# Local attention on tiles of eight rows by sixteen queries, an uneven split of tap sets, and an exponential's bias made by ScalarE

**Profile.** One profiled execution on the slowest core, in us unless ns is written; L12 is line 12 of the kernel. 1 busy time (PEld: TensorE's weight loads), 2 busy tenths in 40 slices (PEclk: granted clock), 3 DMA queues, 4 the chain that ended last, 5 costly groups with the idle time before them and its releaser, 6 DMA issues. The chain is left out here.

```text
span 17402.5 us, 328700 instructions
## 1 busy us (share of the span) xinstructions
PE 12215.3 (70%) x123156; PEld 8679.4 (50%) x123156; DVE 10625.9 (61%) x18618; ACT 5074.4 (29%) x9372; POOL 7572.8 (44%) x7580
## 2 busy tenths in 40 slices
PE   2323231644455228889888888886999999999987
PEld 1000000311111105777777777774588888888866
DVE  3666666566666643887877877785244444444444
ACT  0000000000000002444444444442255555555542
POOL 3777777677777732555555555552000000000000
PEclk8666665877777659999999999998999999999999
DMA  5334333433333332333333333333100000000010
GB/s 151 103 103 124 103 103 103 128 105 105 109 103 104 105 96 87 81 82 81 81 82 79 81 81 81 82 80 89 55 3 3 3 3 3 3 3 3 3 31 21
DMA packets 654345, 1238.62 MB, mean 71 GB/s; under 512 B 334002, under 2 KB 373810, under 8 KB 649196
## 3 DMA queue, kind: packets, MB, share of 16 engines
q0 software_dynamic: 360960, 994.30, 20.5%
q1 hardware_dynamic: 244480, 206.85, 4.0%
q10 hardware_dynamic: 47488, 17.32, 0.4%
HBM read 1135.97 MB, written 117.63 MB: 72 GB/s over the span
## 5 line engine op out<-in xcount | busy, mean ns | idle before, releaser
L1429 DVE TENSOR_REDUCE at_ntop<-at_p_s 128x1 f32<-128x1024 f32 x2060 | 2521.4, 1224 | 2919.3 <-PE at_p_s L1235 2811.1
L1249 PE MATMUL at_p_mix<-at_mixw,at_prob 128*128 128x128 f32 x32768 | 4140.0, 280 | 0.0
L1249 PEld LDWEIGHTS at_p_mix<-at_mixw,at_prob 128*128 128x128 f32 x32768 | 3997.3, 195 | 247.1 <-issue 17.6
L1378 ACT ACTIVATE at_att<-at_p_mix 128x512 f32<-128x512 f32 x4096 | 2412.8, 596 | 3966.2 <-PE at_p_mix L1249 3966.1
L1193 POOL DMA_INDIRECT at_G<-tab_b,at_idx x2368 | 2592.2, 1095 | 721.7 <-issue 721.7
L453 POOL DMA_INDIRECT db_G<-tab_b,db_idx x2368 | 2361.2, 997 | 779.2 <-issue 721.0
L1235 PE MATMUL at_p_s<-at_ksb,at_qt_h 128*128 128x512 f16 x8240 | 2182.1, 388 | 578.7 <-ACT at_prob L1367 522.9
L1367 ACT ACTIVATE at_prob<-at_p_s,at_bias 128x1024 f32<-128x1024 f32 x2060 | 2285.7, 1110 | 968.5 <-DVE at_bias L1430 968.1
L453 POOL DMA_INDIRECT da_G<-tab_a,da_idx x2176 | 2193.1, 1008 | 703.8 <-issue 663.4
L1275 PEld LDWEIGHTS at_p_net<-at_att,at_vsb 128*64 128x64 f32 x65536 | 2008.7, 140 | 322.4 <-issue 322.3
L1275 PE MATMUL at_p_net<-at_att,at_vsb 128*64 128x64 f32 x65536 | 2114.3, 225 | 0.0
(11 more groups left out here) (245 smaller groups left out, 12137.4 us busy)
## 6 DMA issues: line engine op xcount, KB each, us to landing
at_tapw<-in_l_tap_b POOLq DMA_DIRECT2D x320, 160.0 KB
db_G<-tab_b,db_idx POOLq DMA_INDIRECT x2368, 2.8
at_G<-tab_b,at_idx POOLq DMA_INDIRECT x2368
da_G<-tab_a,da_idx POOLq DMA_INDIRECT x2176, 2.8
at_tapw<-in_l_tap_b POOLq DMA_DIRECT2D x192, 128.0 KB
tab_b<-fimg SPq DMA_DIRECT2D x16, 1089.0 KB
xh<-gn_xout SPq DMA_DIRECT2D x8, 2048.0 KB, 6.3
v<-qkv_vs SPq DMA_DIRECT2D x16, 1024.0 KB, 4.6
```

The lines of the kernel that those rows point to most:

```text
L1249: last = nc.tensor.matmul(p_mix[:, m % MIXB, t, :], prob[:, j % 2, keys:keys + PT], mixw[:, j % 2, keys // CH, :, :].rearrange("p h q -> p ...
L1378: nc.scalar.activation(att[:, j, m * MB:(m + 1) * MB, :, :].rearrange("p t h q -> p (t h q)"), p_mix[:, m % MIXB, :, :].rearrange("p t k - ...
L1429: step.link(nc.vector.tensor_reduce(ntop[:, parity, c:c + 1], p_s[:, c % 2, :], AX.X, ALU.max, negate=True))
```

**Starting point.**

| what | us |
|---|---|
| median of 3 runs | 17396.09 (17387.83 to 17399.43) |
| profiled execution, its own time | 17404.14 |
| its span in the trace | 17402.5 |
| TensorE matmul busy | 12215.3 (70%) |
| VectorE busy | 10625.9 (61%) |
| GpSimd busy | 7572.8 (44%) |
| ScalarE busy | 5074.4 (29%) |
| DMA_INDIRECT of the patches beside image 0's attention, GpSimd busy | 2592.2 (2368 of them) |

**Reference program.**

```python
def _L2_conv_ref(x, ...):            # layer 2, on image x of 128 channels, 64x64 pixels
    q, k, v = ...                    # 8 heads, 16 wide; v: 64 wide
    att = jnp.einsum('bhnd,bhdm->bhnm', q, k) * SCALE
    att = jnp.einsum('bhnm,gh->bgnm', att, w_th1) + b_th1[None, :, None, None]
    att = jax.nn.softmax(att, axis=-1)
    att = jnp.einsum('bhnm,gh->bgnm', att, w_th2) + b_th2[None, :, None, None]
    net = jnp.einsum('bhnm,bhmd->bhnd', att, v)
    ...
    return _conv1x1(jax.nn.relu(net), w_proj, b_proj)

def _L3_conv_ref(x, w1, w2, w3):     # layer 3: local attention, 7x7 window
    x1 = conv1x1(x, w1)
    x2 = conv1x1(x, w2)
    x3 = conv1x1(x, w3)
    win_k = local_windows(x2, KH, KW)
    sim = jnp.einsum('nchw,knchw->nhwk', x1, win_k)
    attn = jax.nn.softmax(sim, axis=-1)
    win_v = local_windows(x3, KH, KW)
    out = jnp.einsum('knchw,nhwk->nchw', win_v, attn)
    return out
...
x = x + _L0_conv_ref(_gn(x), ...)    # deformable convolutions, 25 and 49 taps in its last stage
x = x + _L1_conv_ref(_gn(x), ...)
x = x + _L2_conv_ref(_gn(x), ...)
x = x + _L3_conv_ref(_gn(x), L3_conv_w1, L3_conv_w2, L3_conv_w3)
```

**Change tried.** Three parts. (1) Layer 3's attention takes tiles of eight rows by sixteen queries; the keys of a tile are 15 rows of 22, 330 in all, in three chunks of five rows (110 keys). A tile has one matrix of scores, three transposes and three products, its scores are made two tiles ahead, and x comes in and goes out in bands of eight rows through four slots. The stage that makes keys and values now makes the keys in 20 chunks of 497 columns and then the values per tile, 64 times three chunks. (2) Beside image 0's attention the eight sets of taps of a group go three, one, one and three to its four blocks, in place of two to each. (3) In the attention of both images, ScalarE adds the bias to a chunk's negated maximum, and VectorE's work per block on the mixing weights is rewritten: two small operations fewer and one large product with other operands.

```diff
-        wz = r.sb("wz", [P, NCH, HEADS])
+        head_w = r.sb("head_w", [P, HEADS, QB])
+        share = r.sb("share", [P, NCH])
...
+            SETS_OF = ((0, 1, 2), (3,), (4,), (5, 6, 7))
...
             def exps(n, parity, c):
+                act.wait_ge(chunk_top, NCH * n + c + 1)
+                nc.scalar.activation(bias[:, parity, c:c + 1], ntop[:, parity, c:c + 1], ACT.Identity,
+                                     bias=b1s[:, 0:1]).then_inc(bias_ready, 1)
                 act.wait_ge(bias_ready, NCH * n + c + 1)
                 nc.scalar.activation(prob[:, parity, c * CH:(c + 1) * CH], p_s[:, c % 2, :], ACT.Exp,
                                      bias=bias[:, parity, c:c + 1], accum_out=zs[:, parity, c:c + 1]).then_inc(exp_done, 1)
...
...
             def top(n, parity, c, step):
                 dve.wait_ge(s_done, NCH * n + c + 1)
-                step.link(nc.vector.tensor_reduce(ntop[:, parity, c:c + 1], p_s[:, c % 2, :], AX.X, ALU.max, negate=True))
-                nc.vector.tensor_tensor(bias[:, parity, c:c + 1], ntop[:, parity, c:c + 1], b1s[:, 0:1],
-                                        ALU.add).then_inc(bias_ready, 1)
-            def row_top(parity, step):
+                nc.vector.tensor_reduce(ntop[:, parity, c:c + 1], p_s[:, c % 2, :], AX.X, ALU.max,
+                                        negate=True).then_inc(chunk_top, 1)
+            def row_top(n, parity, step):
+                dve.wait_ge(chunk_top, NCH * n + NCH)
...
                 dve.wait_ge(exp_done, NCH * (n + 1))
-                step.link(nc.vector.tensor_scalar(fac[:, :], fac[:, :], PROB_FLOOR, 0.0, ALU.subtract, ALU.max))
                 step.link(nc.vector.tensor_tensor(z[:, :], fac[:, :], zs[:, parity, :], ALU.mult))
                 step.link(nc.vector.tensor_reduce(zt[:, :], z[:, :], AX.X, ALU.add))
                 step.link(nc.vector.reciprocal(zt[:, :], zt[:, :]))
-                step.link(nc.vector.scalar_tensor_tensor(wz[:, :, :], fac[:, :].unsqueeze(2).to_broadcast([P, NCH, HEADS]),
-                                                         zt[:, 0:1], w2[:, :].unsqueeze(1).to_broadcast([P, NCH, HEADS]),
-                                                         ALU.mult, ALU.mult))
-                shape = [P, NCH, HEADS, QB]
-                nc.vector.tensor_tensor(mixw[:, parity, :, :, :], own_query[:, :, :].unsqueeze(1).to_broadcast(shape),
-                                        wz[:, :, :].unsqueeze(3).to_broadcast(shape), ALU.mult).then_inc(mixw_ready, 1)
+                step.link(nc.vector.tensor_scalar(share[:, :], fac[:, :], PROB_FLOOR, zt[:, 0:1], ALU.subtract, ALU.mult))
+                table = head_w[:, :, :].rearrange("p h q -> p (h q)").unsqueeze(1).to_broadcast([P, NCH, P])
+                nc.vector.tensor_tensor(mixw[:, parity, :, :, :].rearrange("p c h q -> p c (h q)"), table,
+                                        share[:, :].unsqueeze(2).to_broadcast([P, NCH, P]), ALU.mult).then_inc(mixw_ready, 1)
...
+            step.link(nc.vector.tensor_tensor(head_w[:, :, :], own_query[:, :, :],
+                                              w2[:, :].unsqueeze(2).to_broadcast([P, HEADS, QB]), ALU.mult))
...
-                        a = 2 * (half * NJ + j)
+                        sets = [8 * half + k for k in SETS_OF[j]] if side else []
                         top(n + 1, (j + 1) % 2, 2, step)
                         if side:
-                            weigh(i, a, step)
-                            join_corners(a, step)
+                            weigh(i, sets[0], step)
+                            join_corners(sets[0], step)
                         top(n + 1, (j + 1) % 2, 3, step)
-                        row_top((j + 1) % 2, step)
+                        row_top(n + 1, (j + 1) % 2, step)
                         if j == 0:
                             dve.wait_ge(q_loaded, 16 * grp + 16)
                         queries(qg[:, j * QB:(j + 1) * QB], (j + 1) % 2, step)
                         if side:
-                            sum_taps(i, a, step)
+                            sum_taps(i, sets[0], step)
                         if j == 1 and not first:
                             rectify(grp - 1, step)
-                        if side:
-                            weigh(i, a + 1, step)
+                        if side and len(sets) > 1:
+                            weigh(i, sets[1], step)
+                            join_corners(sets[1], step)
                         top(n + 2, j % 2, 0, step)
                         weights(n + 1, (j + 1) % 2, step)
-                        if side:
-                            join_corners(a + 1, step)
-                            sum_taps(i, a + 1, step)
+                        if side and len(sets) > 1:
+                            sum_taps(i, sets[1], step)
+                            weigh(i, sets[2], step)
+                            join_corners(sets[2], step)
                         top(n + 2, j % 2, 1, step)
+                        if side and len(sets) > 1:
+                            sum_taps(i, sets[2], step)
...
-    CROWS = 7
-    CW = CROWS * WP
-    NCHUNK = B * WP // CROWS
-    KR = 2 + 2 * R
-    KEYS = KR * WP
-    TILES = B * NT
+    QH, QW = 8, 16
+    KW = QW + 2 * R
+    KC = 3
+    CROWS = 5
+    KROWS = KC * CROWS
+    CK = CROWS * KW
+    KEYS = KROWS * KW
+    ACROSS = HW // QW
+    BAND = QH * HW
+    BANDS = N // BAND
+    IN_IMAGE = ACROSS * BANDS
+    TILES = B * IN_IMAGE
+    COLS = 497
+    NCOL = 20
+    TOTAL = COLS * NCOL
+    SLOTS = 4
...
+    def window(img, at, rows, cols):
+        part = img[:, at:at + rows * WP] if isinstance(at, int) else img[:, bass.ds(at, rows * WP)]
+        return part.rearrange("p (h w) -> p h w", w=WP)[:, :, 0:cols]
...
+                    for s in range(2):
+                        t = 2 * i + s
+                        act.wait_ge(x3_done, t + 1)
+                        act.sem_inc(waited_act, 1)
+                        nc.scalar.activation(win[:, s, :, :], window(xp, corner(t), KROWS, KW), ACT.Copy).then_inc(win_ready, 1)
...
+                pe.sem_inc(x3_done, 2)
+                pe.wait_ge(loaded, 32)
+                pe.wait_ge(img_loaded, 16 * B)
+                with pe.Fori(0, NCOL // 2) as i:
                     for s in range(2):
                         k = 2 * i + s
-                        act.wait_ge(done, k + 1)
-                        act.sem_inc(waited_act, 1)
-                        nc.scalar.activation(win[:, s, :], xp[:, bass.ds(k * CW, CW)], ACT.Copy).then_inc(win_ready, 1)
-                        act.wait_ge(done, k + 3)
-                        act.sem_inc(waited_act, 1)
-                        nc.scalar.activation(x2[:, bass.ds(k * CW, CW)], p_2[:, s, 0:CW], ACT.Copy).then_inc(x2_copied, 1)
-            @block.tensor
-            def _(pe):
-                pe.sem_inc(done, 2)
-                pe.wait_ge(loaded, 32)
-                with pe.Fori(0, NCHUNK // 2) as i:
+                        pe.wait_ge(x2_copied, k + 1)
+                        nc.tensor.matmul(p_2[:, s, 0:COLS], w23[:, 0, :], xp[:, bass.ds(k * COLS, COLS)],
+                                         start=True, stop=True).then_inc(x2_done, 1)
+                with pe.Fori(0, TILES // 2) as i:
+                    for s in range(2):
+                        t = 2 * i + s
+                        pe.wait_ge(win_ready, t + 1)
+                        pe.wait_ge(x3_copied, t + 1)
+                        for c in range(KC):
+                            last = nc.tensor.matmul(p_3[:, s, c, :],
+                                                    win[:, s, c * CROWS:(c + 1) * CROWS, :].rearrange("p h w -> p (h w)"),
+                                                    w23[:, 1, :], start=True, stop=True)
+                        last.then_inc(x3_done, 1)
...
+                        dve.wait_ge(x2_done, k + 1)
+                        nc.vector.tensor_scalar(x2[:, bass.ds(k * COLS, COLS)], p_2[:, s, 0:COLS], 1.0, None,
+                                                ALU.mult).then_inc(x2_copied, 1)
+                with dve.Fori(0, TILES // 2) as i:
                     for s in range(2):
-                        k = 2 * i + s
-                        dve.wait_ge(done, k + 3)
-                        nc.vector.tensor_scalar(x3[:, bass.ds(k * CROWS, CROWS), :], p_3[:, s, 0:CROWS, :], 1.0, None,
+                        t = 2 * i + s
+                        dve.wait_ge(x3_done, t + 3)
+                        nc.vector.tensor_scalar(x3[:, bass.ds(t * KC, KC), :], p_3[:, s, 0:KC, :], 1.0, None,
                                                 ALU.mult).then_inc(x3_copied, 1)
...
-            p_s = r.ps("p_s", [P, 2, 2, 512])
-            p_t = r.ps("p_t", [WP, KR, P])
-            p_o = r.ps("p_o", [P, 4, P])
+            p_s = r.ps("p_s", [P, 2, 512])
+            p_t = r.ps("p_t", [CK, KC, 512])
+            p_o = r.ps("p_o", [P, 512])
+            p_f = r.ps("p_f", [P, 512])
...
```

(127 more changed lines are left out.)

52 lines of the change are left out of this document (24 added, 28 removed).

**Effect.** Faster: a run takes 1.8% less time than it did.

The changed kernel takes 17083.68 us (median of 4 runs, 17072.48 to 17094.06), the kernel before 17391.96 us in the same comparison: 308 us less, ratio 0.9823, 95% interval 0.9806 to 0.984. The profiled execution spans 17070.8 us, 331.7 less than before; it was the shortest of the four runs of the changed kernel.

What follows compares the result with a forecast made beforehand. Image 0's attention was taken as bound by TensorE and VectorE in turn, image 1's by TensorE, layer 3 by a loop of dependent steps. 385 + 120 - 12 = 493 us less gave 16,900 us, between 16,680 and 17,120.

Steps and rivals of the forecast that it cites:

- Image 0's attention, predicted 385 us less: Image 0's attention, bound by TensorE and VectorE in turn: uneven sets and less VectorE work save 1.5 us in each of 256 blocks.
- a block at 18.5 us after the change: Image 0's attention: a block goes from 20.0 to 18.5 us, not the 17.4 us if all fitted, as gathering limits it.
- the ideal: Image 0's attention: if VectorE's load fitted TensorE's long blocks, a block would take about 17.4 us, 660 us less over 256.
- VectorE's trim: Image 0's attention: VectorE's own work falls by about 0.9 us per block, four bias adds and one small product.
- Layer 3, predicted 108 us less: Layer 3: tiles go from 5.0 to 3.1 us, 120 us less over 64, against 12 us more for keys and values.
- Making keys and values: Layer 3's stage making keys and values: 78 us before and some 90 after, 12 us more.
- Image 1's attention, predicted unchanged: Image 1's attention, without taps: it stays as it is, TensorE being full at 985 us busy of 1000.
- The slower end: Image 0's attention: three gathered sets starve VectorE, delaying maxima and TensorE; 256 us more there, 17,545 us in all; slower 0.03.

**Why the prediction was right in direction and range, and wrong in its terms.**

The prediction was 493 us less, 16,900 us, in a range of 16,680 to 17,120; measured were 308 us less, 17,084 us. Two of its terms were off in opposite directions. That the time fell into the range was in part luck: with the 131 us that image 0's attention really gave, layer 3 at the predicted 108 us and image 1's attention unchanged, it would have been about 17,150 us.

**The main cause of the measured outcome.** The largest part is layer 3: 172 us of the 332 by which the profiled execution got shorter (515.4 to 343.5 us). It takes both the smaller tile and the scores two tiles ahead. The smaller tile halves TensorE's work per tile, from 4.47 us to 2.25 us, both at a granted clock of 1.00. But with the small tile alone, scores one tile ahead, layer 3 took 474.3 us, only 41 less than before: the loop of scores, mask, maximum, exponential and transposes then sets the pace, TensorE is busy 74% of the time, and its clock falls to 0.74. The second tile of lead takes mask, maximum and exponential out of that loop and gave the other 131 us. The lead without the small tile was not run; as TensorE was busy 4.47 of 5.12 us before, it could have given at most 0.65 us per tile, 42 us in all (an estimate).

The second part, 131 us, is the attention of image 0. With two sets of taps in every block again, the stage was still 89 us shorter than before; with the bias put back on VectorE alone, and the uneven split kept, it lost 110 of the 131. So VectorE's shorter work gave more there than the split did, though about half of each of the two figures is busy time of TensorE at a granted clock that differs by 0.01, which was not explained.

**Image 0's attention, predicted 385 us less, measured 131.** The step that failed is the size of one term: a block at 18.5 us after the change; it is 5065.3/256 = 19.8. A small error stood against it: the block before was taken as 20.0 us and is 5196.7/256 = 20.3. The prediction saw that GpSimd has two buffers, can't run ahead, and is asked for three sets in a row, and then allowed only about 1 us per block over the ideal for it. In fact it is asked for six in a row: sets go three, one, one, three and again three, so the last block of a group and the first of the next follow each other with three each. VectorE waited 332 us for patches from 7000 to 11700 us, where it had waited 25. With only the first tap of each set gathered, and all of VectorE's work left in, the stage fell from 5065 to 4856 us: 209 us, or 0.8 us per block, are the gathers. With three taps of each set gathered VectorE's wait was gone too (0.6 us of 1000), but the stage took 4940 us, at a granted clock of 0.95 in place of 0.97. A turn of a buffer in the changed kernel's timeline took 18.0 us: 8.8 until VectorE frees it, 7.4 to issue five gathers, 1.9 until VectorE begins with them. With two buffers that is 9.0 us per set, against 7 when three sets share a block of 21 us. GpSimd is still idle for up to 8.8 us at a time in the same window, waiting for VectorE to free a buffer, and two buffers can't carry that slack over. Its average load (14.7 us of 20 per block) did not show it. A third buffer would be the direct test, and was not run.

**What the split is worth.** Undoing the uneven split cost 42 us of the stage with all gathers, and 176 us with one gather per set. So matching VectorE's load to TensorE's long blocks was a right idea, of which the supply of patches took back three quarters.

**What is left at free supply.** A block takes 18.97 us with one gather per set, 0.5 above the predicted 18.5, against 17.4 in image 1's attention. TensorE then still waits 161 us for the rectified values in 4500 (VectorE makes them behind the taps in its queue) and 74 for exponentials, and its clock is 0.97, not 1.00. These two were not separated further.

**VectorE's trim.** It was counted (about 0.9 us per block) but only as a share of the split's gain, and some gain is there in both splits. With four operations, 0.64 us per block, put back on VectorE, a block took 0.43 us longer: 0.23 of them are TensorE's waiting, 0.20 its busy time at the lower clock. That VectorE's queue is the bound wherever patches, maxima and taps share it fits the first half; the second is open.

**Layer 3, predicted 108 us less, measured 172.** The mechanism was right, the size too small: 3.1 us per tile was estimated and 2.47 measured (5.0 read before, 5.12 on average), which makes 169 us in place of 120. Making keys and values was put at 12 us more and took 87.1 us in place of 83.6, 3.5 more; layer 3 outside the tiles got 3 us shorter as a whole.

**Image 1's attention, predicted unchanged, measured 25 us less.** TensorE is busy 986 us of 1000 there, and the profiled execution had a clock of 1.00 in place of 0.99. The kernels with other splits, fewer gathers or the other order in layer 3 have the same code for this stage and took 4468 to 4472 us, as the kernel before did, and the changed kernel's own runs spread over 22 us. So this is not shown to be an effect of the change.

**The slower end** (a block at 21 us because three sets hold up the maxima) did not come: the waits for patches cost less than VectorE's shorter work and the matched load gained.

**What to carry to other kernels.**

Before work is bunched to match another engine's load, add up the turn of the ring that feeds it at the bunched rate (issue, landing and the consumer's hold time, divided by the number of buffers), not the producer's average load, and write the pattern out twice in a row to see the longest bunch. On an in-order engine that serves both a side job and the critical chain, a small operation moved to an idle engine may be worth a good part of its length. In a short loop of dependent steps, look at a smaller step and one more iteration of lead together, and at the granted clock: here either alone was worth some 40 us (the lead alone by estimate) and both 172, and the gaps of the loop went with a lower clock.

**What the runs showed of the hardware that was not expected.**

- In layer 3 with the small tile and scores one tile ahead, TensorE was busy 74% in short bursts at a granted clock of 0.74; two tiles ahead it was busy 91% at 1.00, and in the kernel before 87% at 1.00 (71.64 of 82 us). Its busy time per tile was 3.35 us at the lower clock and 2.25 us at the higher for the same matmuls.
- In image 0's attention the granted clock differed between kernels with nearly equal busy time: 0.95 with three gathers per set and 0.97 with one (4225 and 4231 us busy of 4500), with 18.12 and 17.84 us of busy time per block, 72 of the 84 us between their stages. The cause was not found.
- Gathers did not slow the VectorE operation that weighs patches: it took 1487 and 1485 ns at 598 and 191 us of GpSimd busy per 1000.
